# Causal attention stage: where a group's rows are loaded, when the first shift rows are turned, and how products for row maxima are spread over a step

**Trace summary.** The page is one execution under the profiler, slowest core; times in us unless marked ns, Lnnn a source line. Parts: engine busy times, 40 slices in busy tenths (PEclk is TensorE's granted clock), DMA queues, the critical chain, the costliest instruction groups (busy, mean ns, idle before and its releaser), DMA issues. The chain is left out here.

```text
span 2452.8 us, 38939 instructions
## 1 busy us (share of the span) xinstructions
PE 1944.5 (79%) x12970; PEld 1033.9 (42%) x12970; DVE 1670.8 (68%) x4201; ACT 1381.0 (56%) x2027; POOL 458.5 (19%) x816
## 2 busy tenths in 40 slices
PE   5699989984879974687799898966646799989838
PEld 3333333333557753464333333336433333333328
DVE  6588788737567777566588788632696688887423
ACT  4146666775368875335266766842443467667712
POOL 4001021120054530220010121123100001210233
PEclk8579999996989996897599999987866799999969
DMA  7700220001110100005502020005117102110024
GB/s 221 138 1 8 31 37 2 1 2 62 69 40 39 40 21 1 1 5 161 75 2 37 2 37 1 2 15 182 46 42 184 16 1 37 22 17 1 2 89 169
DMA packets 47527, 113.89 MB, mean 46 GB/s; under 512 B 11952, under 2 KB 21426, under 8 KB 43144
## 3 DMA queue, kind: packets, MB, share of 16 engines
q1 hardware_dynamic: 40308, 96.84, 17.0%
q0 software_dynamic: 5088, 11.24, 1.5%
q10 hardware_dynamic: 1964, 3.70, 0.4%
HBM read 62.39 MB, written 32.64 MB: 39 GB/s over the span
## 5 line engine op out<-in xcount | busy, mean ns | idle before, releaser
L1129 ACT ACTIVATE probs<-score 128x1024 f32<-128x1024 f32 x960 | 828.4, 897 | 496.2 <-PE score L1230 488.9
L1302 DVE TENSOR_REDUCE max_part<-stat 128x1 f32<-128x512 f32 x1152 | 720.9, 683 | 122.9 <-PE stat L1182 119.9
L1299 DVE CUSTOM_DVE_ANT_0 masked_scores<-stat,mask_row 128x128 f32<-128x128 f32 (+3 forms) x768 | 339.6, 487 | 193.7 <-PE stat L1182 190.8
L1244 PE MATMUL pv<-probs,v_ones 128*9 128x512 f32 (+3 forms) x3840 | 454.1, 546 | 1.1 <-ACT out_turned L1122 0.6
L1182 PE MATMUL stat<-first_group_k,first_group_q 64*128 64x512 f32 (+2 forms) x960 | 349.7, 504 | 53.2 <-DVE max_part L1302 24.3
L1182 PE MATMUL stat<-group_k,group_q 64*128 64x512 f32 (+2 forms) x960 | 275.6, 419 | 29.6 <-DVE max_part L1302 19.1
L1230 PE MATMUL score<-first_group_q,first_group_k 64*128 64x512 f32 x960 | 224.1, 423 | 73.0 <-DMA first_group_q<-row_max_turned 58.0
L1182 PEld LDWEIGHTS stat<-first_group_k,first_group_q 64*128 64x128 f32 x960 | 164.6, 213 | 274.9 <-DVE max_part L1302 159.9
L1230 PE MATMUL score<-group_q,group_k 64*128 64x512 f32 x960 | 199.7, 416 | 34.6 <-ACT probs L1129 20.2
L1182 PEld LDWEIGHTS stat<-group_k,group_q 64*128 64x128 f32 x960 | 126.9, 185 | 220.3 <-DVE max_part L1302 137.6
L1087 POOL TENSOR_SCALAR_AFFINE_SELECT probs<-probs 128x256 f32<-128x256 f32 x384 | 152.8, 406 | 307.3 <-ACT probs L1129 305.1
(11 more groups left out here) (369 smaller groups left out, 2474.8 us busy)
## 6 DMA issues: line engine op xcount, KB each, us to landing
tile_wv<-expert_wv SPq DMA_DIRECT2D x38, 512.0 KB
q_parts<-early_parts_t SPq DMA_DIRECT2D x21, 512.0 KB, 3.8
k_parts<-early_parts_t SPq DMA_DIRECT2D x12, 512.0 KB, 4.6
group_k<-k_parts SPq DMA_DIRECT2D x24, 256.0 KB, 13.9
group_q<-q_parts SPq DMA_DIRECT2D x24, 256.0 KB, 20.1
head_q<-q_parts SPq DMA_DIRECT2D x32, 128.0 KB
head_k<-k_parts SPq DMA_DIRECT2D x32, 128.0 KB
first_group_q<-pad_rows SPq DMA_DIRECT2D x6, 512.0 KB, 5.5
```

The costliest lines, as they stand in the source:

```text
L1129: nc.scalar.activation(probs[:, n % PSLOTS, :, 0:width], sc[m % 2][:, :, 0:width], ACT.Exp, scale=scale).then_inc(slot_read.sem, 1)
L1244: last = nc.tensor.matmul(acc[32 * h:32 * h + D + 1, f:BANK], v9[:, kt, g * HG + h, :], probs[:, (2 * t + h // 2) % PSLOTS, h % 2, 0:BANK ...
L1299: nc.vector.tensor_tensor_reduce(masked[:, at % 2, 0:width], ring[bank % RBANKS][:, 0:width], w["mask_row"][:, BANK - width:BANK], 1.0, NE ...
L1302: nc.vector.reduce_max(into, ring[bank % RBANKS][:], AX.X).then_inc(stat_used.sem, 1)
```

**Timings so far.**

| | before |
|---|---|
| time, median of 3 | 2465.72 us |
| profiled execution: its own time / span | 2454.59 / 2452.8 us |
| busy TensorE (PE) / VectorE (DVE) / ScalarE (ACT) / GpSimd (POOL) | 1944.5 / 1670.8 / 1381.0 / 458.5 us |
| exponentials of the three attention stages, first start of scores in the first stage | x960, 83.2 us |
| second group's rows in the first stage, from issue to landing: pads of q, pads of k, keys, queries | 9.2, 13.4, 18.6, 25.8 us |

**Task.**

```python
scores = jnp.einsum('bqhd,bkhd->bhqk', q, k) / jnp.sqrt(jnp.float32(D))   # D = 8, 16 heads
causal = jnp.tril(jnp.ones((T, T), dtype=bool))                          # T = 2048
scores = jnp.where(causal, scores, jnp.float32(-1e+30))
p = jax.nn.softmax(scores, axis=-1)
y = jnp.einsum('bhqk,bkhd->bqhd', p, v).reshape(B, T, C)
```

**Change tried.**

1. The loads of the second group's rows, and the fill of its pad rows, are issued after the third unit's shift rows instead of ahead of the second unit's.
2. The products ahead of the first step are split: the first unit's and two more, then the turn of its shift rows, then ten more. Before, all stood ahead of the turn. Both plan 28 banks there.
3. The stream of maxima consists of single banks (one head) instead of pairs (two heads). A step's banks are spread evenly over three places, with equal weight for each step; before, the weight followed the step's width. The three places are now behind the first half of the next scores, behind the product with the values, and behind the second half of the scores; before, each stood ahead of these.
4. A unit's shift is turned at the latest two steps ahead of its first step.

```diff
-AHEAD = 6
+AHEAD = 12
...
-        stream += [(u, s, c, hp) for s in range(QC) for c in range(j + 1) for hp in range(PAIRS)]
+        stream += [(u, s, c, h) for s in range(QC) for c in range(j + 1) for h in range(HG)]
...
-    weight = [3 * BANK + 4 * step_width(steps, t) for t in range(len(steps))]
-    fills = {(-1, FILLS - 1): list(range(due[0][0] + AHEAD))}
+    weight = [1.0] * len(steps)
+    fills = {(-1, 0): list(range(due[0][0] + 2)), (-1, 1): list(range(due[0][0] + 2, due[0][0] + AHEAD))}
...
-            shifts.setdefault(max(done, 0) + 1, []).append(u)
+            shifts.setdefault(min(max(done, 0) + 1, first[u] - 2), []).append(u)
...
-                pad_rows(sp, w, uq[1], uk[1], padded[1])
-                load_group(1)
                 todo = [(t, 1, u) for t, units in SHIFTS.items() for u in units]
                 todo += [(LAST[(g - GBUFS + 1) * NQ - 1] + 1, 0, g) for g in range(GBUFS, NG)]
                 for _, is_shift, what in sorted(todo):
                     if is_shift:
                         load_shift(what)
+                        if what == 2:
+                            pad_rows(sp, w, uq[1], uk[1], padded[1])
+                            load_group(1)
...
-                def max_pair(n):
-                    for i in range(2):
-                        rows, bank = head_rows(2 * hp + i), 2 * n + i
...
+                def max_product(n):
+                    b, at, rows = g % GBUFS, j * BANK + s * P, head_rows(h)
...
-                fill(-1, FILLS - 1)
+                fill(-1, 0)
                 turn_shift(0)
+                fill(-1, 1)
...
                 for t in range(NS + 1):
-                    fill(t, 0)
                     if t + 1 < NS:
                         scores(t + 1, 0)
-                    fill(t, 1)
+                    fill(t, 0)
                     if t > 0:
                         pv(t - 1)
-                    fill(t, 2)
+                    fill(t, 1)
                     if t + 1 < NS:
                         scores(t + 1, 1)
+                    fill(t, 2)
```

More of the change, by code:

```diff
@@ L932 @@
 FILLS = 3
-AHEAD = 6
+AHEAD = 12
 LEAD = 4
-def step_width(steps, t):
-    u, kt = steps[t]
-    return BANK - max(0, kt - QC * UNITS[u][1]) * P
 def attention_plan():
@@ L1020, in attention_stage @@
         NL = NROWS * 16
-        OWN = [2 * n + i for n, (u, s, c, hp) in enumerate(STREAM) if c == UNITS[u][1] for i in range(2)]
+        OWN = [n for n, (u, s, c, h) in enumerate(STREAM) if c == UNITS[u][1]]
         DIAG = [t for t, (u, kt) in enumerate(STEPS) if kt >= QC * UNITS[u][1]]
         AT = {item: m for m, item in enumerate(SLOT)}
-        BANKS_TO = [2 * (max(n for n, item in enumerate(STREAM) if item[0] == u) + 1) for u in range(NU)]
+        BANKS_TO = [max(n for n, item in enumerate(STREAM) if item[0] == u) + 1 for u in range(NU)]
         def first_col(t):
@@ L1106, in _ @@
                 nc.gpsimd.memset(v9[:], 1.0).then_inc(v_cleared.sem, 1)
-                ended = [max([t for (t, _), items in FILL.items() if max(items) >= BANKS_TO[u] // 2 - 1 and min(items) < BANKS_TO[u] // 2]) for u in range(NU)]
+                ended = [max([t for (t, _), items in FILL.items() if BANKS_TO[u] - 1 in items]) for u in range(NU)]
                 todo = [(t, 1, mask_probs, t) for t in DIAG]
@@ L1171, in _ @@
             def _(pe):
-                def max_pair(n):
-                    u, s, c, hp = STREAM[n]
+                def max_product(n):
+                    u, s, c, h = STREAM[n]
                     g, j = UNITS[u]
-                    b, at = g % GBUFS, j * BANK + s * P
+                    b, at, rows = g % GBUFS, j * BANK + s * P, head_rows(h)
                     width = (s + 1) * P if c == j else BANK
-                    for i in range(2):
-                        rows, bank = head_rows(2 * hp + i), 2 * n + i
[L1180 to L1183, removed]
+                    if n >= RBANKS:
+                        pe.wait_ge(stat_used.sem, stat_used.at(n + 1 - RBANKS))
+                    nc.tensor.matmul(ring[n % RBANKS][:, 0:width], rounded(uq[b][rows, h // 2, at:at + P]), rounded(uk[b][rows, h // 2, c * BANK:c * BANK + width]),
+                                     start=True, stop=True, tile_position=(rows.start, 0)).then_inc(stat_full.sem, 1)
                 def fill(t, third):
                     for n in FILL.get((t, third), []):
-                        u, s, c, hp = STREAM[n]
+                        u, s, c, h = STREAM[n]
                         g = UNITS[u][0]
-                        if (s, c, hp) == (0, 0, 0):
+                        if (s, c, h) == (0, 0, 0):
                             if u < 2:
@@ L1199, in fill @@
                                 pe.wait_ge(padded[1].sem, padded[1].at(NPADS * 16))
-                        max_pair(n)
+                        max_product(n)
                 def wait_slot(m):
@@ L1284, in _ @@
                 ahead_of = {u: min([n for (at, _), items in FILL.items() for n in items if at >= t + 3] + [len(STREAM)]) for t, units in OUTS.items() for u in units}
-                for n, (u, s, c, hp) in enumerate(STREAM):
+                for n, (u, s, c, h) in enumerate(STREAM):
                     for done in range(NU):
@@ L1288, in _ @@
                             invert(done)
-                    if u >= 2 and (s, c, hp) == (0, 0, 0):
+                    if u >= 2 and (s, c, h) == (0, 0, 0):
                         dve.wait_ge(max_ready.sem, max_ready.at(u - 1))
[L1291 to L1303, removed]
+                    into = mpart[:, u % 2, h * QC + s, c:c + 1]
+                    dve.wait_ge(stat_full.sem, stat_full.at(n + 1))
+                    if c == UNITS[u][1]:
+                        width, at = (s + 1) * P, OWN.index(n)
+                        if at >= 2:
+                            dve.wait_ge(stat_used.sem, stat_used.at(OWN[at - 2] + 1))
+                        nc.vector.tensor_tensor_reduce(masked[:, at % 2, 0:width], ring[n % RBANKS][:, 0:width], w["mask_row"][:, BANK - width:BANK], 1.0, NEG,
+                                                       ALU.add, ALU.max, accum_out=into).then_inc(stat_used.sem, 1)
+                    else:
+                        nc.vector.reduce_max(into, ring[n % RBANKS][:], AX.X).then_inc(stat_used.sem, 1)
+                    if n + 1 == BANKS_TO[u]:
                         row_max(u)
@@ L1318, in attention_stage @@
             sig.done(HG * 16 * NU // 2)
-        stat_full.done(2 * len(STREAM))
-        stat_used.done(2 * len(STREAM))
+        stat_full.done(len(STREAM))
+        stat_used.done(len(STREAM))
         max_step.done(counts[0])
```

**Predicted.** Bound by TensorE and VectorE together in the steady part, by waits for shift rows at stage starts. 3 x (13 + 3 + 9) = 75 us and 15 us off 2465.7 gave about 2376 us, range 2315 to 2430.

**Outcome.** The kernel now needs 3.2% less time.

The kernel takes 2386.35 us after the change (2383.24 to 2388.36, 4 runs) against 2464.31 us before (4 runs): a ratio of 0.9681, 95% interval 0.9655 to 0.9706. That is 78 us less, and faster beyond doubt.

What follows compares the result with a forecast made beforehand.

Steps and rivals of the forecast that it cites:

- The load's term: At each stage's start, loading the second group later cuts TensorE's 16 us wait to 3 us: 13 us saved a stage.
- The early turn's term: At each stage's start, turning the first shift 10 banks earlier hides TensorE's 3.4 us wait: 3 us saved a stage.
- The clock's term: After the gap at each stage's start, full clock comes some 20 us sooner, worth about 9 us a stage.
- The plan's term: Banks planned one by one feed VectorE more evenly, which idles for TensorE's maxima mostly at the starts: 15 us in all.
- The other side: Single banks break head pairs on TensorE, costing 90 us; without clock gain the kernel takes about 2507 us; slower 0.05.
- over 30 us until its first use: The second group's later load has over 30 us until its first use and should land in time.

**Why the prediction was right, and where its terms were off.**

The forecast was 2376 us with a range of 2315 to 2430, faster; the kernel takes 2386.35 us, 78 us less than the 2464.31 of before, where 90 were forecast. Two terms were off in opposite directions, so part of the closeness is luck.

**The main cause.** TensorE stood idle at the start of each stage for small transfers that came behind a large load. Before, 4 MB of pads and rows (4 x 512 KB and 8 x 256 KB) of the second group stood ahead of the 4 KB shift transfers of the second unit on SyncE's queue, and TensorE stood idle 16 us in each of three stages until these landed. With nothing but the load moved behind the third unit's shift, the kernel took 2423.44 us, 39 us less, half of the whole gain, and the wait was 3.31 us. The rest is the new plan of the maxima and the earlier turn of the first shift. Taken one after another, by profiled spans the plan gives 24.4 us, then the early turn 14.9, then the later load 28.5, together the 67.8 us; by medians they give 36, 16 and 24. So the load is the largest part by spans, and by medians it can't be told from the plan (39 and 36 us, each alone).

The timeline of the kernel before agrees in detail with the wait for the load: ScalarE copied the turned maxima at 102.7 us, SyncE had issued the last transfer by 105.9 us, and scores started only at 119.54, about when the query rows, issued by 92.3 us, had landed after 25.8 us. On this the Trainium skill says in "DMA: Bandwidth & Descriptors", section "Queues, rings and completion order", that each DMA engine consumes the descriptors of a ring in ring order. By that rule a small transfer behind a large one waits for it, and the trace agrees with its 16.08 us. That the load was in the way is shown; that it was by its order in the queue, and not because the small transfers shared the DMA engines with it (0.86 busy from 103 to 119.5 us), is argued, as no run issued them on another queue during the load.

**The load's term** was 13 us a stage. The waits give 16.08 - 4.13 = 12 us; the part alone gives 39 / 3 = 13 us by medians and 10 by spans. The mechanism is right and the size near. Put back into the finished kernel the early load cost 24 us (28.5 by spans); the early turn, which lets SyncE start the group's load sooner too, had already cut that gap from 16.16 to 14.15 us.

**The early turn's term** was 3 us a stage. The 3.40 us ahead of the first scores are gone in the trace. Timed between two kernels with the early load, the step is 16 us, 5 a stage: 3.4 us, and the 2.0 us by which the other gap shrinks there. Right in mechanism, a little small. No run has it beside the later load alone.

**The clock's term is the step that failed.** I forecast full clock 20 us sooner once the gap was gone, worth 9 us a stage. First, the gap was not gone: 4.13 us were left, since four transfers are issued one after another at 0.6 to 0.8 us each and then have to land. Second, the slow stretch did not begin with the gap. Before the change TensorE was at 0.50 from 83 to 103 us too, ahead of the gap, while busy 19.35 us of 20. Let A be the time from a stage's first scores to the second group's first scores, summed over the three stages. The traces' records of the clock give:

| profiled kernel | A | at 0.50 in A | of this in the gaps | outside the gaps |
|---|---|---|---|---|
| before | 472.6 | 181.3 | 48.1 | 133.2 |
| load alone moved | 436.2 | 146.8 | 10.0 | 136.8 |
| after | 427.0 | 151.8 | 12.4 | 139.4 |
| after, second shift turned a step sooner (no gap) | 404.5 | 110.0 | 0 | 110.0 |
| after, weight by width | 444.9 | 189.0 | 12.4 | 176.6 |

Full clock did come 20 us sooner in the first stage (130 us against 150), but those 20 us are the idle time that went. TensorE's time at 0.50 outside the gaps did not fall, so the clock gave back nothing of the 27 us that the three stages were to gain by it. In A the change saved 15.2 us a stage, of which 12 are the wait; the new plan of the maxima (single banks, new places, equal weight), with load and turn as before, took 11.4 us off A, 3.8 a stage, and is enough for the rest. Closing the gap altogether does pay: with the second shift turned a step sooner the kernel takes 2355.41 us, 31 us less again, where the gaps were 12.3 us. But of the other 19 us only 10.2 lie in A, 3.4 a stage and not 9.

**The plan's term** was 15 us in all. Alone, with load and turn as before, it takes 2426.6 us, 36 us less (24.4 us by the profiled spans). The steady part, from the second group's first scores on, gave 16.4 us, already more than the term, which was to cover the starts too; A gave 11.4. With only the weight by width put back, the kernel took 2408.15 us, 22 us more, 17.9 us of it in A (by spans). There this kernel also ran 37 us longer at 0.50, which can account for it; what brought the clock down is open. This overshoot made up for most of the clock's term, so the total landed 10 us from the forecast for partly wrong reasons.

**The other side**, 90 us for broken pairs of heads, did not come. TensorE's busy time at the maxima did grow, from 349.7 + 275.6 = 625.3 us to 364.2 + 337.4 = 701.6 us, and fell back to 622.6 us with pairs kept. The stages did not grow with it: all of TensorE's busy time went from 1944.5 to 1936.0 us, as a lone product runs beside the scores of the other row half, and keeping the pairs took 2397.81 us, not less. "TensorE: Matmul & The Clock Gate" of the Trainium skill, section "Part 3: Packing small matmuls — row/col tiling", has products in different row groups run at the same time. In this trace a sum of busy time that grows by 76 us beside a span that does not grow agrees with it.

The later load did land in time, but with little to spare. It was issued from 140.4 to 146.2 us, and its last rows were there after 21.8 us, at about 168 us. The first products that read them are those of the second group's maxima, at 172.3 us; its scores follow at 221.5 us. The forecast's "over 30 us until its first use" holds only from the first issue, 32 us.

**What to carry to other kernels.**

Read the wait just ahead of an idle engine by transfer, and look at what stands before that transfer on its queue: a few KB that gate a stage should not follow megabytes that nobody needs for another 100 us. Before a gap is charged with a slow clock, look at the clock ahead of the gap too, and add up the time at the low clock outside the gaps: here cutting 16 us to 4 left it as it was (133 and 139 us), and only closing the gap brought it down (110 us). When a plan of work is changed, measure its effect at the start of a stage and in the steady part apart, the latter in stages that ran at full clock throughout: equal banks per step were worth 3.1 us of 296 there. And a load that is moved back has to be there for its first reader, which need not be the product that one has in mind.

**What the hardware showed unexpectedly.**

The granted clock came back late. In the first stage TensorE ran at 0.50 (the level of 1.2 GHz) for 30 us after the gap of 16.08 us, for 36 us after one of 3.31 us and for 25 us after one of 4.13 us, while it was 91 to 100% busy. It did so without a gap as well: with the second shift turned a step sooner it was at 0.50 from the first scores at 79.5 us to 116 us, busy 34.74 us of the 36.00 to 115.5.

Executions of one kernel differ with their mean clock: 11 of the kernel before range from 2452.68 us at 0.878 to 2476.78 us at 0.862. Between two executions of one kernel a difference of 10 us is best read with the clock beside it. Between kernels the mean clock is itself a result of the change: idle time at 0.50 that goes raises it, and the kernel without gaps has 0.888 where the kernel after has 0.877.
